# The first attention's start: five tiles measured first, queries turned ahead of keys, an early Exp table

## What was changed

VectorE measures five places first (tiles 0 to 3 and the last); tiles 4 to 7 follow in step -3, tiles 8 to 15 in steps 0 and 1, tiles 16 to 32 two at a time in steps 3 to 11, each lot with its own inverse root. The load of tiles 4 to 7 moves behind the weights and the first two tables of rotary factors. The value weights are rounded and split one step later. In steps -1, 0 and 1 all engines take queries i+2 ahead of keys i+2. ScalarE runs a one-column Exp in step -1.

```diff
-FIRST_PLACES = 8
+FIRST_TILES, SECOND_TILES, THIRD_TILES = 4, 8, 16
...
+        QUERIES_FIRST = range(-1, 2)
+        REST_STEPS = range(3, 12)
... (sync)
             load_tiles(0)
             sp.dma_start(X[:, TILES+1, :], x[:, TILES-1, :]).then_inc(before_loaded, 16)
-            load_tiles(1)
             sp.dma_start(ident[:, :], D['ident']).then_inc(tables_loaded, 16)
...
-            for n in range(TURN_SLOTS): load_turns(n)
+            for n in range(2): load_turns(n)
+            load_tiles(1)
+            for n in range(2, TURN_SLOTS): load_turns(n)
... (gpsimd)
-            pool.wait_ge(weights_high, 2)
-            pool.tensor_tensor(w_low[:, :, INNER:], whole_qkv[:, :, INNER:], w_high[:, :, INNER:].bitcast(F32),
-                    ALU.subtract).then_inc(v_weights_low, 1)
             for i in STEPS:
...
+                if n == 0:
+                    (the same three lines, behind x_low of place 0)
... (tensor)
             def turn_keys(n):
                 pe.wait_ge(keys_added, 2*(n+1))
-                if is_window(n-1):
+                if n-2 in QUERIES_FIRST:
+                    pe.wait_ge(queries_high_ready, n)
+                    pe.wait_ge(queries_low_ready, n)
+                elif n-3 in QUERIES_FIRST:
+                    pe.wait_ge(keys_high_ready, n)
+                    pe.wait_ge(keys_low_ready, n)
+                elif is_window(n-1):
...
             def turn_queries(w):
                 pe.wait_ge(queries_added, 2*w)
-                pe.wait_ge(keys_high_ready, w+1)
-                pe.wait_ge(keys_low_ready, w+1)
+                keys_before = w if w-2 in QUERIES_FIRST else w+1
+                pe.wait_ge(keys_high_ready, keys_before)
+                pe.wait_ge(keys_low_ready, keys_before)
...
                 if is_position(i): score(i, 0)
+                if i in QUERIES_FIRST: turn_queries(i+2)
                 if is_position(i+3): project_qk(i+3)
                 if is_position(i): score(i, 1)
-                if is_position(i+2): turn_keys(i+2)
+                if is_position(i+2) and i not in QUERIES_FIRST: turn_keys(i+2)
                 if is_position(i+3): project_v(i+3)
+                if i in QUERIES_FIRST: turn_keys(i+2)
...
-                if is_window(i+2): turn_queries(i+2)
+                if is_window(i+2) and i not in QUERIES_FIRST: turn_queries(i+2)
... (scalar; keys_part and queries_part change places in the same way)
+                if i == -4: round_weights(v_weights_loaded, slice(INNER, 2*INNER))
+                if i in QUERIES_FIRST: queries_part(i+2)
...
+                if i == -2: take_root(act, second)
+                if i == -1:
+                    act.wait_ge(cleared, 1)
+                    act.activation(warmed[:, :], ones[:, 0:1], ACT.Exp)
... (vector)
-            FIRST = list(range(FIRST_PLACES))+[TILES+1]
-            REST = [range(8, 16), range(16, 24), range(24, TILES+1)]
+            FIRST = list(range(FIRST_TILES))+[TILES+1]
...
+            def measure_lot(lot, tiles, begin, end):
+                for t in tiles: measure(t)
+                dve.wait_ge(tiles_measured, tiles[-1]+2)
+                for t in tiles: ins = dve.bn_aggr(moments[:, t, :], sums[:, t, :])
+                if tiles[-1]+1 < end: return
+                ins.then_inc(lot['aggregated'], 1)
+                dve.wait_ge(lot['aggregated'], 1)
+                dve.tensor_scalar(lot['var'][:, :], moments[:, begin:end, 1], LN_EPS, None, ALU.add).then_inc(lot['step'], 1)
...
                 if is_position(i+3): key_turn(i+3)
+                if i in QUERIES_FIRST: queries_part(i+2)
                 if is_window(i+3): query_turn(i+3)
                 if is_position(i+2): keys_part(i+2)
+                if i == -3: measure_lot(second, range(FIRST_TILES, SECOND_TILES), FIRST_TILES, SECOND_TILES)
+                if i == -1: invert_root(dve, second, ((0, SECOND_TILES-FIRST_TILES, inv_dev[:, FIRST_TILES:SECOND_TILES]),))
+                if i == 0: measure_lot(third, range(SECOND_TILES, SECOND_TILES+4), SECOND_TILES, THIRD_TILES)
+                if i == 1: measure_lot(third, range(SECOND_TILES+4, THIRD_TILES), SECOND_TILES, THIRD_TILES)
+                if i == 2: invert_root_alone(dve, third, inv_dev[:, SECOND_TILES:THIRD_TILES])
...
-                if is_window(i+2): queries_part(i+2)
+                if is_window(i+2) and i not in QUERIES_FIRST: queries_part(i+2)
...
-                if 0 <= i < len(REST): measure_rest(i)
+                if i in REST_STEPS:
+                    begin = THIRD_TILES+2*(i-REST_STEPS[0])
+                    measure_lot(rest, range(begin, min(begin+2, TILES+1)), THIRD_TILES, TILES+1)
+                    if i == REST_STEPS[-1]: invert_root_alone(dve, rest, inv_dev[:, THIRD_TILES:TILES+1])
```

More of the change, by code:

```diff
@@ L374, in windowed_attention @@
         tiles_measured = sem("l_tiles_measured")
-        first = deviation_buffers(nc, ctx, 'd0', FIRST_PLACES+1)
-        rest = deviation_buffers(nc, ctx, 'd0_rest', RING-1-FIRST_PLACES)
+        first = deviation_buffers(nc, ctx, 'd0', FIRST_TILES+1)
+        second = deviation_buffers(nc, ctx, 'd0_second', SECOND_TILES-FIRST_TILES)
+        third = deviation_buffers(nc, ctx, 'd0_third', THIRD_TILES-SECOND_TILES)
+        rest = deviation_buffers(nc, ctx, 'd0_rest', TILES+1-THIRD_TILES)
+        warmed = sb("f_warmed", [P, 1])
         ffn = feed_forward_of(ctx, ((p_qk[:, :], p_v[:, :]), (p_turn[:, :, :].rearrange("p m q -> p (m q)"), p_scores[:, 0, :],
@@ L462, in _ @@
                             ALU.subtract).then_inc(low_ready, 1)
+                if n == 0:
+                    pool.wait_ge(weights_high, 2)
+                    pool.tensor_tensor(w_low[:, :, INNER:], whole_qkv[:, :, INNER:], w_high[:, :, INNER:].bitcast(F32),
+                            ALU.subtract).then_inc(v_weights_low, 1)
                 if is_position(i): mask(i, 0)
@@ L618, in _, with round_weights @@
             take_root(act, first)
-            for loaded, columns in ((qk_weights_loaded, slice(0, INNER)), (v_weights_loaded, slice(INNER, 2*INNER))):
+            def round_weights(loaded, columns):
                 act.wait_ge(loaded, 16)
                 act.copy(w_high[:, :, columns], whole_qkv[:, :, columns]).then_inc(weights_high, 1)
+            round_weights(qk_weights_loaded, slice(0, INNER))
             def store_values(n):
@@ L668, in _ @@
                 if is_position(i+4): split_x(i+4)
+                if i == -4: round_weights(v_weights_loaded, slice(INNER, 2*INNER))
+                if i in QUERIES_FIRST: queries_part(i+2)
                 if is_position(i): exponentiate(i, 1)
-                if is_position(i+2): keys_part(i+2)
+                if is_position(i+2) and i not in QUERIES_FIRST: keys_part(i+2)
                 if is_position(i+3): store_values(i+3)
+                if i in QUERIES_FIRST: keys_part(i+2)
+                if i == -2: take_root(act, second)
+                if i == -1:
+                    act.wait_ge(cleared, 1)
+                    act.activation(warmed[:, :], ones[:, 0:1], ACT.Exp)
                 if is_position(i): exponentiate(i, 2)
@@ L700, in _ @@
             dve.wait_ge(first['aggregated'], 1)
-            dve.tensor_scalar(first['var'][:, 0:FIRST_PLACES], moments[:, 0:FIRST_PLACES, 1], LN_EPS, None, ALU.add)
-            dve.tensor_scalar(first['var'][:, FIRST_PLACES:], moments[:, TILES+1:RING, 1], LN_EPS, None,
+            dve.tensor_scalar(first['var'][:, 0:FIRST_TILES], moments[:, 0:FIRST_TILES, 1], LN_EPS, None, ALU.add)
+            dve.tensor_scalar(first['var'][:, FIRST_TILES:], moments[:, TILES+1:RING, 1], LN_EPS, None,
                     ALU.add).then_inc(first['step'], 1)
[L704 to L716, removed]
+            invert_root(dve, first, ((0, FIRST_TILES, inv_dev[:, 0:FIRST_TILES]),
+                    (FIRST_TILES, FIRST_TILES+1, inv_dev[:, TILES+1:RING])))
+            def measure_lot(lot, tiles, begin, end):
[6 more added lines that the diff above has]
+                dve.tensor_scalar(lot['var'][:, :], moments[:, begin:end, 1], LN_EPS, None, ALU.add).then_inc(lot['step'], 1)
             def split_weights():
```

## The computation

```python
mu = jnp.mean(x, -1, keepdims=True)
var = jnp.mean((x - mu) ** 2, -1, keepdims=True)
xn = (x - mu) * jax.lax.rsqrt(var + LN_EPS) * ln_g + ln_b
qkv = xn @ w_qkv.T
qk, v = jnp.split(qkv, 2, axis=-1)              # 8 heads of 64
bq = to_buckets(qk) * dh ** (-0.5)              # [heads, windows, 128, 64]
bk = _look_around(to_buckets(qk), -1.0)         # keys of three windows
bv = _look_around(to_buckets(v), -1.0)
bq = bq * cos(qf) * qs + _rotate_half(bq) * sin(qf) * qs
bk = bk * cos(freqs) * inv_s + _rotate_half(bk) * sin(freqs) * inv_s
attn = softmax(where(mask, NEG, einsum('bwie,bwje->bwij', bq, bk)))
out = einsum('bwij,bwje->bwie', attn, bv)       # heads joined again
x = _layernorm(x + out @ w_out.T)               # three more layers follow
```

## Baseline

| | |
|---|---|
| median of 3 runs | 1029.11 us (1027.76 to 1029.33) |
| the profiled execution's own time | 1029.31 us |
| its span, slowest core | 1027.5 us (cores 1025.1 to 1027.5) |
| TensorE (PE) busy | 924.2 us, 90% |
| VectorE (DVE) busy | 617.6 us, 60% |
| ScalarE (ACT) busy | 597.5 us, 58% |
| GpSimd (POOL) busy | 438.2 us, 43% |
| granted TensorE clock, mean by core | 0.959 to 0.963 |
| PE busy by fortieth of the span (25.7 us), in tenths, the first eight | 2 6 6 7 9 9 9 9 |

### Profiler output for the unedited kernel

How to read it: one execution, slowest core, us unless ns; L and a number is a source line. 1 busy time by engine, 2 the same in 40 slices (tenths; PEclk the granted TensorE clock), 3 DMA queues, 4 the chain that set the end, 5 groups by cost and what they waited for, 6 DMA issues and landing times. The chain is left out here.

```text
span 1027.5 us, 21706 instructions; the slowest of 8 cores (1025.1 to 1027.5 us)
## 1 busy us (share of the span) xinstructions
PE 924.2 (90%) x8683; PEld 691.7 (67%) x8683; DVE 617.6 (60%) x1309; ACT 597.5 (58%) x804; POOL 438.2 (43%) x497
## 2 busy tenths in 40 slices
PE   2667999999999999979999999879899999998583
PEld 1556888888888888867899999867732322434352
DVE  4677777777777777666655565379910090412684
ACT  1564666666666666635445555034499899896221
POOL 3564666666666666541320000034505277800241
PEclk9888999999999999989999999979999999999797
DMA  8100000000000030010000000016648864200000
GB/s 248 54 11 7 14 16 12 12 13 12 12 12 12 12 95 7 2 37 2 1 1 2 1 1 1 1 59 163 180 102 158 122 101 81 54 1 16 0 1 24
DMA packets 39964, 42.62 MB, mean 41 GB/s; under 512 B 10228, under 2 KB 33544, under 8 KB 39744
## 3 DMA queue, kind: packets, MB, share of 16 engines
q1 hardware_dynamic: 30928, 34.46, 13.7%
q0 software_dynamic: 8928, 6.70, 3.8%
HBM read 33.49 MB, written 7.60 MB: 40 GB/s over the span
## 5 line engine op out<-in xcount | busy, mean ns | idle before, releaser
L633 ACT ACTIVATE f_probs<-pf_scores 128x768 f32<-128x768 f32 (+2 forms) x136 | 105.3, 775 | 139.4 <-PE pf_scores L542 137.1
L2546 ACT ACTIVATE probs<-scores 128x1536 f32<-128x1536 f32 x126 | 175.5, 1444 | 17.7 <-PE scores L2490 9.3
L444 POOL TENSOR_TENSOR f_probs<-f_probs,seen 128x512 f32<-128x512 f32 x128 | 146.9, 1168 | 37.1 <-ACT f_probs L633 37.1
L542 PE MATMUL pf_scores<-queries_high,f_key_parts 128*128 128x384 f32 (+2 forms) x272 | 95.8, 354 | 20.8 <-DVE queries_low L768 10.6
L2512 PE MATMUL out_strips<-probs,V_all 128*32 128x512 f32 (+2 forms) x792 | 101.7, 582 | 0.0
L542 PE MATMUL pf_scores<-queries_low,f_key_parts 128*128 128x384 f32 (+2 forms) x272 | 91.6, 339 | 0.0
L565 PE MATMUL pf_out<-f_probs,f_values 128*32 128x128 f32 x3072 | 89.7, 273 | 0.0
L565 PEld LDWEIGHTS pf_out<-f_probs,f_values 128*32 128x32 f32 x3072 | 85.2, 110 | 5.7 <-issue 0.4
L739 DVE TENSOR_TENSOR f_products<-pf_qk,f_turns 128x512 f32<-128x512 f32 x132 | 81.8, 681 | 5.3 <-PE pf_qk L493 5.3
L461 POOL TENSOR_TENSOR x_low<-x_whole,x_high 128x256 fp32r<-128x256 f32 x34 | 28.8, 847 | 130.4 <-issue 104.3
L1409 DVE TENSOR_TENSOR h_low<-hidden,h_high 128x512 fp32r<-128x512 f32 x64 | 55.6, 872 | 41.1 <-ACT h_high L1371 40.6
(11 more groups left out here) (288 smaller groups left out, 2482.3 us busy)
## 6 DMA issues: line engine op xcount, KB each, us to landing
k_parts<-parts SPq DMA_DIRECT2D x16, 384.0 KB, 4.3
key_rows<-k_parts SPq DMA_DIRECT2D x48, 128.0 KB, 5.8
f_turns<-in_turned SPq DMA_DIRECT2D x34, 128.0 KB, 2.1
X<-in_x SPq DMA_DIRECT2D x8, 512.0 KB, 11.4
ffn_weights<-in_w SPq DMA_DIRECT2D x2, 1024.0 KB, 10.0
query_rows<-q_parts SPq DMA_DIRECT2D x24, 64.0 KB
ffn_weights<-in_w_qkv SPq DMA_DIRECT2D x2, 512.0 KB, 11.0
key_rows<-in_kpos SPq DMA_DIRECT2D x8, 128.0 KB, 3.4
```

The lines of the kernel that those rows point to most:

```text
L444: pool.tensor_tensor(met, met, seen[:, side, table:table+1, :].to_broadcast([P, 4, P]), ALU.mult).then_inc(masked, 1)
L542: mm = pe.matmul(p_scores[:, head, q], keys[:, n%3, pair, head, :], queries[:, pair, head].rearrange("p s q -> p (s q)")[:, q], start=m == ...
L633: act.activation(probs[:, n%4, 2*pair:2*pair+2, slots[0]:slots[-1]+1, :].rearrange("p h s q -> p h (s q)"), p_scores[:, :, slots[0]*P:(slo ...
L2546: act.activation(probs[:, n%4, 0:(end-first)*BANK], scores[:, n%2, 0:end-first, :].rearrange("p a b -> p (a b)"), ACT.Exp).then_inc(exps_d ...
```

## A guess before measuring

In the first 90 us nothing is saturated and chains of dependent work bound the kernel, with TensorE 100% busy later. Terms 5 + 6.5 + 1 + 5.5 - 3.5 = 14.5 us gained give 1014.5 us, range 1008 to 1022.

## Measured

New time over old: 0.9926, so faster.

The changed kernel takes 1022.01 us (median of 5 runs, 1020.11 at best); its ratio to the kernel before is 0.9926, with a 95% interval of 0.9913 to 0.9940. That is 7.6 us less by the ratio and 7.1 by the medians, about half of the 14.5 us forecast, and lies at the upper edge of the forecast range of 1008 to 1022. The profiled execution took 1022.01 us, with a span of 1020.4 us on its slowest core (cores 1017.2 to 1020.4).

What follows compares the result with a forecast made beforehand.

Steps and rivals of the forecast that it cites:

- the opening: Up to the first projection: first normalisation near 9 instead of 15.30 us, projection near 15.5 instead of 20.46; 5 us gained.
- Queries ahead of keys: Steps -1 to 1: queries turned before keys bring first scores closer and shorten steps 0 and 1; net 6.5 us gained.
- The step that failed: First scores, at 40.28 us before: queries turned as soon as they are added bring them about 4 us closer.
- The chain of steps 0 and 1: Keys then queries in series, 12.0 us; in the new order some 2 us shorter in each step.
- the return to the old order: At step 2, keys go ahead of queries again; this gives about 1.5 us back.
- The Exp dummy: One-column Exp in step -1 for an early Exp table: 1 us gained.
- Measuring in small lots: ScalarE's 5.83 us wait for x goes, as 4-tile lots and moved chain fit into waits: 5.5 us gained.
- the charge: Steps 3 to 11: the other 17 tiles cost about 0.85 us per step, then a 3.3 us chain; 3.5 us charged.
- The feared case: Steps 3 to 11: VectorE becomes the limit, TensorE gets half its clock for longer; whole gain lost, 1032 us.

## Afterwards

### Why the direction was right and the gain half of the forecast

Times here are starts of the first score product of a pipeline step, averaged over the eight cores. The changed kernel reaches step 22 at 308.8 us where the kernel before reached it at 317.0. These 8.2 us hold the whole gain, and the kernel ends at 0.9926 of its old time, 7.6 us less; 14.5 were forecast. Differences between two such starts are good to about 1 us.

**The main cause of the gain is the opening.** Measuring five places instead of nine, with the second 512 KB of x loaded behind the weights, starts the first projection at 14.2 us instead of 20.1. Before, VectorE's weight split and GpSimd's split of the value weights stood in the way as well as the late normalisation. The gain passes through whole: when the second lot was loaded first and awaited again, the first projection started 3.5 us later and step 22 3.6 us later, and with only the order of keys and queries put back the kernel was ahead of the one before by 6.0 us at the first projection and still by 6.3 at step 4. How the other 2.4 us divide between fewer places and the later split of the value weights no run separates; by the rows it is 0.6 and 1.8. The forecast had 5 for this step of the sum.

**Queries ahead of keys: right mechanism, too large a term.** I had put 6.5 us net on it. With keys first again and all else kept, step 22 came at 313.1, so it is worth 4.3 (3.4 to 4.3 by which run it is set against). The step that failed said that queries turned as soon as they are added bring the first scores 4 us closer. They came 1.9 closer (31.9 against 33.8), since TensorE walks its steps in order: the early turn of the queries waits 2.70 us for GpSimd's additions, the projection stands behind it, and VectorE takes the low parts of those queries only after the products of that projection. The chain of steps 0 and 1, forecast 2 us shorter in each, is 11.6 and 10.8 us long instead of 11.9 and 11.5 with keys first. The 1.5 us charged for the return to the old order did not come due either: steps 2 and 3 together are 1.3 us shorter with queries first before them.

**The Exp dummy: worth nothing.** I had put 1 us on it. Without it the first scores start at the same 31.9 us, and step 22 at 309.3 instead of 308.8, a difference that runs alike in this part also show. Before, the table load (1.28 us at 40.02) already ran beside the first scores; now it follows the key parts directly, dummy or not.

**Measuring in small lots: the step that failed most.** The forecast said that the 4-tile lots and the moved chain fit into waits, and took 5.5 us for it. The chain of the third lot's inverse root, fourteen small operations, was to run while VectorE waits for ScalarE; in the kernel before that wait was 3.28 us, and fourteen such operations took 3.0. But GpSimd was adding and masking at that time, and the first six operations took 0.57 to 1.08 us each, one per GpSimd operation, against 0.17 for the other eight. The chain ran from 64.14 to 70.6 us, 6.5 us instead of 2.8, and the scores of step 3 waited 6.43 us for what comes behind it. Holding GpSimd back until the chain had ended, with the chain left in its place, made every operation 0.17 us and shortened the way from step 2 to step 22 from 254.5 to 250.1 us; putting the chain behind the low parts of the queries made it 249.5 (each good to about 0.5). As it stands, then, the move out of steps 0 to 2 gained nothing: with keys first in both, steps 2 and 3 together take 31.3 us, and took 31.4 before, although 7 us of statistics and root have left step 2 and only the third lot's root has come in.

The Trainium skill, "SBUF — State Buffer", section "SBUF: two separate sides", says that VectorE and GpSimd hold a shared pair of ports as an exclusive lock for a whole instruction, the other engine being blocked meanwhile, and that the VectorE operations that need it are those with two SBUF inputs (against a GpSimd operation that reads SBUF) or in a two-port mode. The trace agrees: operations of 128x8 numbers in SBUF lasted as long as the GpSimd operation beside them (0.57 to 1.08 us against 0.17), while the low parts of the keys, which read PSUM and one SBUF operand, took 1.39 us for the pair beside GpSimd's masks as they did elsewhere. Some of the chain's first six operations have a single input; in which mode these ran the trace does not show.

**Steps 3 to 11: the charge was nearly right in size by luck, and wrong in kind.** I charged 3.5 us for two tiles a step on a VectorE that was busy 38.83 of 50 us, and for the last root. I also took a step for 8 us; it lasts 12.35. The nine lots cost nothing, every step from 4 to 11 being 12.35 us long before and after. Only the last root costs, although no GpSimd operation runs beside it and its operations take 0.18 us each: it stands between the inverse totals and the work that the next step begins with, and made step 12 14.6 us long. With that root left out, and the lots kept, it was 12.3. So 2.3 us, all of it the chain's.

**The sum as measured:** opening 5.9, queries first 4.3, measuring up to step 3 about 0.3 (the remainder, less than the runs differ by), last root -2.3: 8.2 us at step 22. Forecast were 5 + 6.5 + 1 + 5.5 - 3.5 = 14.5. The feared case, VectorE as the limit of steps 3 to 11, did not come: from 90 to 184 us TensorE was busy 94.00 of 94 us at a granted clock of 1.00.

### What to carry to other kernels

A wait of an engine is room for moved work only if that work keeps its duration there: look at what the neighbouring engine does in the same microseconds, here small VectorE operations beside GpSimd ones, each of which then costs as much as a GpSimd operation (0.6 to 1.1 us, not 0.17). Many short dependent operations are then costly; here statistics in lots of two tiles were free, and the fourteen-operation root was not, in either place: 4.4 to 5.0 us beside GpSimd's work, and 2.3 without any. In an in-order pipeline an operation moved ahead also holds back all that stands behind it on its engine, so count the wait in front of the moved operation as well as the one that it ends.

### What the runs showed of the hardware

The lock-step of VectorE with GpSimd was unexpected in its exactness: 0.57, 0.67, 0.65 and 0.64 us beside additions of about 0.7, 1.08 and 1.07 beside masks of 1.1, then 0.17 at once. GpSimd itself was not slowed there (1.43 and 1.41 us for two additions, 1.40 and 1.42 with VectorE kept away). It can be: in the opening of the changed kernel its low part of the first x took 1.44 us beside VectorE's split of the first weights, which began first, and 0.78 the next time.

```profile
12.94 1.22 DVE L741 TENSOR_TENSOR first_weights_low<-ffn_weights,first_weights_high 128x1024 fp32r<-128x1024 f32 x1
13.29 1.44 POOL L464 TENSOR_TENSOR x_low<-x_whole,x_high 128x256 fp32r<-128x256 f32 x1 [8.05 <-ACT x_high L656]
...
17.03 0.78 POOL L464 TENSOR_TENSOR x_low<-x_whole,x_high 128x256 fp32r<-128x256 f32 x1
```

The stall also shows in TensorE's granted clock, behind it. Over the first 5 us of step 3, which in the changed kernel follow 6.43 us of idleness on core 4, the clock was 0.50 to 0.58 on all eight cores (0.50 is its lower level, 1.2 GHz, and 1.00 its upper, 2.4 GHz). With GpSimd held, where that idleness was 2.98 us on core 4, it was 0.66 on five cores and 1.00 on three, core 4 among them; with the root later it was 1.00 on six. The score products just behind the stall took 0.52 us, and the same kind 0.34 at the full clock. This is part of why taking away a delay of 3.7 us (6.5 - 2.8) gave 4.4 to 5.0: step 3 itself became 1.2 us shorter in both runs (13.0 us instead of 14.2).

```profile
72.00:77.00 5.00, 4.71 (x13) 4.16 (x14) 1.58 (x5) 1.22 (x2) 0.73 (x1) 0.52 0.00 0
```

```profile
67.00:72.00 5.00, 4.59 (x17) 4.11 (x18) 3.15 (x7) 1.58 (x3) 4.39 (x6) 0.69 0.00 0
```

The first row is the changed kernel's core 4 (step 3 from 72.29), the second core 0 of the one with GpSimd held (step 3 from 67.4), both by engine with the clock behind GpSimd's time.
